# Eight tiles of x between w1 and W, masks of W on GpSimd, column sums of W on VectorE

## What was changed

The loads of x0 and x1 move from between the last w1 blocks to behind them, and x6 and x7 from behind W to in front of it. The masks of W are multiplied on GpSimd instead of VectorE. The column sums of W are no longer 32 products with a matrix of ones on TensorE within the joint f products; VectorE adds the 32 chunks up, and one product with ones follows y product 7. The statistics 0 and 1 leave the w1 stage, all squares go through one buffer, and the programs of the engines are put in a new order around it. The sparse mask and two constants load only once six blocks of w1 are used. The products of the groups stand at other chunks.

```diff
...
-            for g in range(1, NGR):
-                if (i, c) == ((6, 8), (9, 24), (13, 8))[g - 1] if g < 4 else (i, c) == (4 * g, 16):
+            for g in range(2, NGR):
+                if (i, c) == ((9, 16) if g == 2 else (13, 8) if g == 3 else (4 * g, 24)):
                     return g
             return None
 
 
+
         def group_small(g):
-            return 1 if g == 0 else 2 + g
+            return 1 + g if g < 2 else 2 + g
...
-            def w_sum(c):
-
-                if c == 0:
-                    t.wait_ge(small_ev, 2)
-                m = t.matmul(ps[7][:, :], onesb[:, :], WmT32[:, c, :],
-                             start=(c == 0), stop=(c == SC - 1))
-                if c == SC - 1:
-                    m.then_inc(small_mm, 1)
...
-                if c >= LAG:
-                    w_sum(c - LAG)
-            for c in range(SC - LAG, SC):
-                w_sum(c)
+                if c == 24:
+                    group_product(1)
             for i in range(EARLY, RC):
                 y_product(i)
+                if i == 7:
+                    t.wait_ge(accw_op, SC)
+                    t.wait_ge(small_ev, 3)
+                    t.matmul(ps[7][:, :], ones[:, :], acc[:, :],
+                             start=True, stop=True).then_inc(small_mm, 1)
                 f_product(i)
...
-            def mask(q):
-                v.wait_ge(W_ld[q % 3], 16 * (q // 3 + 1))
-                v.wait_ge(fm_ld[q % 3], 16 * (q // 3 + 1))
-                w = WmT[:, q * 2048:(q + 1) * 2048]
-                v.tensor_tensor(w, w, fms[:, (q % 3) * 2048:(q % 3 + 1) * 2048],
-                                ALU.mult).then_inc(w_mask, 1)
+            def w_accumulate(c):
+                v.wait_ge(w_mask, c // 4 + 1)
+                if c == 0:
+                    v.wait_ge(small_mm, 1)
+                    v.tensor_copy(acc[:, :], WmT32[:, 0, :]).then_inc(accw_op, 1)
+                else:
+                    v.wait_ge(accw_op, c)
+                    v.tensor_tensor(acc[:, :], acc[:, :], WmT32[:, c, :],
+                                    ALU.add).then_inc(accw_op, 1)
...
-                if b == 6:
-                    statistics(0)
-                    statistics(1)
-            statistics(2)
-            statistics(3)
+            for j in range(4):
+                statistics(j)
             group_first(0)
             statistics(4)
-            mask(0)
-            mask(1)
             statistics(5)
-            mask(2)
             group_second(0)
-            for q in range(3, NQ):
-                mask(q)
             statistics(6)
             statistics(7)
             group_first(1)
-            for i in range(4):
+            for c in range(12):
+                w_accumulate(c)
+            group_second(1)
+            for i in range(EARLY):
                 f_evacuate(i)
-            group_second(1)
-            f_evacuate(4)
-            f_evacuate(5)
+            for c in range(12, SC):
+                w_accumulate(c)
             statistics(8)
             y_evacuate(6)
-            statistics(9)
             f_evacuate(6)
             y_evacuate(7)
+            statistics(9)
+            f_evacuate(7)
             statistics(10)
-            f_evacuate(7)
             statistics(11)
             group_first(2)
...
-                if j == 2:
+                if j == 0:
                     s.wait_ge(a_mm, 32)
-                elif j >= 1:
+                else:
                     s.wait_ge(xsq_read, j)
-                s.activation(xsq(j), xt(j), AF.Square).then_inc(x_sq, 1)
+                s.activation(xsq, xt(j), AF.Square).then_inc(x_sq, 1)
...
+            def column_sums_w():
+                s.wait_ge(small_mm, 4)
+                s.activation(csW[:, :], ps[7][:, :], AF.Identity).then_inc(small_ev, 1)
...
+            for i in (2, 4):
+                prepare(i)
+                prepare(i + 1)
+                gelu(i)
+                gelu(i + 1)
+            square(8)
+            column_sums_w()
             for i in range(4):
                 prepare_w(i)
-            square(8)
-            root(1)
-            prepare(4)
-            prepare(5)
-            prepare_w(4)
-            prepare_w(5)
-            gelu(4)
-            gelu(5)
+            prepare_y(6)
+            prepare_y(7)
             square(9)
-            prepare(6)
             gelu(6)
+            for i in range(4, 8):
+                prepare_w(i)
+            gelu(7)
             square(10)
...
+            def mask(q):
+                g_.wait_ge(W_ld[q % 3], 16 * (q // 3 + 1))
+                g_.wait_ge(fm_ld[q % 3], 16 * (q // 3 + 1))
+                w = WmT[:, q * 2048:(q + 1) * 2048]
+                g_.tensor_tensor(w, w, fms[:, (q % 3) * 2048:(q % 3 + 1) * 2048],
+                                 ALU.mult).then_inc(w_mask, 1)
...
-                if n == 48:
-                    x_load(0)
-                elif n == 52:
-                    x_load(1)
-            for j in range(2, 6):
+            x_load(0)
+            g_.dma_start(out=perm[:, :], in_=perm_in[:, :]).then_inc(c_ld[2], 16)
+            for j in range(1, XS):
                 x_load(j)
+            w_load(0)
+            w_load(1)
+            w_load(2)
             for q in range(NQ):
-                w_load(q)
-            x_load(6)
-            x_load(7)
-            for i in range(4):
+                mask(q)
+                if q + 3 < NQ:
+                    w_load(q + 3)
+            for i in range(EARLY):
                 bias(i)
             for j in range(8, 8 + EARLY):
                 x_load(j)
             for i in range(4):
                 add_w(i)
                 add_gelu(i)
-            bias(4)
-            bias(5)
-            for i in (4, 5):
+            bias(6)
+            bias(7)
+            for i in range(4, 8):
                 add_w(i)
                 add_gelu(i)
-            for i in (6, 7):
-                bias(i)
-                add_w(i)
-                add_gelu(i)
-                x_load(i + 8)
+            x_load(14)
+            x_load(15)
...
+            sy.wait_ge(w1_used, 6)
+            for k in range(SC):
+                mask_load(k)
             sy.dma_start(out=b2B[:, :], in_=b2_in[:, :]).then_inc(c_ld[0], 16)
             sy.dma_start(out=diag[:, :], in_=diag_in[:, :]).then_inc(c_ld[1], 16)
-            for k in range(SC):
-                mask_load(k)
...
```

More of the change, by code:

```diff
@@ L24 @@
 NGR = RC // 4
-LAG = 12
 UB = 7
@@ L70, in build_program @@
         ones = E(nc.sbuf_tensor("ones", [128, 128], F32))
-        onesb = E(nc.sbuf_tensor("onesb", [128, 128], BF16))
         R = E(nc.sbuf_tensor("R", [128, 32], F32))
@@ L103, in build_program @@
         acc_op = sem("acc_op")
+        accw_op = sem("accw_op")
         ones_set = sem("ones_set")
-        w_mask = sem("w_mask")
         x_sum = sem("x_sum")
@@ L123, in build_program @@
         gelu_done = sem("gelu_done")
+        w_mask = sem("w_mask")
         u_a = sem("u_a")
@@ L139, in build_program @@
         fms = aux.ap().bitcast(BF16)
-        xsq_late = w1r.ap()[:, 8192:16384].bitcast(F32)
-        xsq_early = WmT.ap()[:, 0:8192].bitcast(F32)
+        xsq = w1r.ap()[:, 8192:16384].bitcast(F32)
         def xt(j):
@@ L154, in xc @@
             return xt(j).rearrange("p (h k l) -> p h k l", h=8, l=4)[:, c // 4, :, c % 4]
-        def xsq(j):
-            return xsq_early if j < 2 else xsq_late
         def x_count(j):
@@ L294, in tensor_program @@
             t.wait_ge(acc_op, SC)
-            t.wait_ge(ones_set, 2)
+            t.wait_ge(ones_set, 1)
             t.matmul(ps[7][:, :], ones[:, :], acc[:, :],
@@ L351, in squares_sum @@
                 v.wait_ge(x_sq, j + 1)
-                sums(xsq(j), S[:, 512 + (j % 4) * 128:512 + (j % 4 + 1) * 128], xsq_read)
+                sums(xsq, S[:, 512 + (j % 4) * 128:512 + (j % 4 + 1) * 128], xsq_read)
             def x_sums(j):
@@ L438, in vector_program @@
             v.memset(ones[:, :], 1.0).then_inc(ones_set, 1)
-            v.memset(onesb[:, :], 1.0).then_inc(ones_set, 1)
             for b in range(NB):
@@ L513, in prepare, with prepare_y @@
             def prepare(i):
+                prepare_y(i)
+                if i >= EARLY:
+                    prepare_w(i)
+            def prepare_y(i):
                 s.wait_ge(st_set, i // 4 + 1)
@@ L529, in prepare @@
                              scale=sti(i, SD)).then_inc(prep_b, 1)
-                if i >= EARLY:
-                    prepare_w(i)
             def prepare_w(i):
                 if i == 0:
-                    s.wait_ge(small_ev, 3)
+                    s.wait_ge(small_ev, 4)
                 if i >= 2:
@@ L546, in gelu, with column_sums_a @@
                 s.activation(ybs(i), ybs(i), AF.Gelu, scale=sti(i, RSTD)).then_inc(gelu_done, 1)
-            def column_sums(dst, n):
-                s.wait_ge(small_mm, n + 1)
-                s.activation(dst[:, :], ps[7][:, :], AF.Identity).then_inc(small_ev, 1)
```

(62 more changed lines are left out.)

## The program it belongs to

```python
# x (2, 4096, 4096); w1, w2, W (4096, 4096); b2 (4096)
xn   = (x - mean(x)) / sqrt(var(x) + 1e-5)          # over the last axis
attn = einsum('ds,td->st', w1, w2) * sparse_mask
y    = gelu(einsum('bds,st->bdt', xn, attn) + b2)   # exact gelu
f    = einsum('bsh,oh->bso', xn, W * mask)
return x + y + f
```

## The kernel as it stood

| | |
|---|---|
| time, median of 3 runs | 1211.08 us (1209.01 to 1258.91) |
| the profiled execution | 1208.43 us; span of the slowest core 1207.0 us |
| TensorE busy | 1133.7 us, 94% of the span |
| VectorE busy | 761.9 us, 63% |
| ScalarE busy | 445.0 us, 37% |
| GpSimd busy | 330.4 us, 27% |
| TensorE idle for w1 in the first 60 us / later | 27.0 us / 18.9 us |
| TensorE idle for a group's sums | 17.4 us in 0 to 620 us |

### One profiled run, no edit

The page is one execution under the profiler, slowest core; times in us unless marked ns, Lnnn a source line. Parts: engine busy times, 40 slices in busy tenths (PEclk is TensorE's granted clock), DMA queues, the critical chain, the costliest instruction groups (busy, mean ns, idle before and its releaser), DMA issues.

```text
span 1207.0 us, 14368 instructions; the slowest of 8 cores (1205.0 to 1207.0 us)
## 1 busy us (share of the span) xinstructions
PE 1133.7 (94%) x5170; PEld 569.7 (47%) x5170; DVE 761.9 (63%) x548; ACT 445.0 (37%) x376; POOL 330.4 (27%) x355
## 2 busy tenths in 40 slices
PE   3879999599998969988999999999999999999998
PEld 1334444245553535544555555555555555555554
DVE  0002122066938798797978787787979787877840
ACT  0000000112325636454463736445454637364431
POOL 2101111001035614143231514142332315141331
PEclk9989999899998989998999999999999999999999
DMA  9999999999597956483847466473838374664100
GB/s 173 173 166 197 188 186 186 181 180 160 125 198 144 165 154 112 99 156 69 163 87 154 79 130 115 96 147 63 161 76 160 75 156 82 129 116 93 44 18 27
DMA packets 45429, 156.46 MB, mean 130 GB/s; under 512 B 5296, under 2 KB 5296, under 8 KB 37168
## 3 DMA queue, kind: packets, MB, share of 16 engines
q0 software_dynamic: 22032, 113.29, 57.7%
q1 hardware_dynamic: 23328, 42.26, 10.8%
HBM read 245.74 MB, written 16.78 MB: 217 GB/s over the span
## 4 chain that ended last, share of the span: by engine, by line
PE 67%; DMA 12%; DVE 10%; issue 5%; ACT 3%; POOL 3%; DVEq 0%; POOLq 0%; ACTq 0%
PE ps L228 28%; PE ps L235 27%; PE ps L282 11%; DMA w1r<-w_in 11%; DVE S L347 7%; ACT w1r L503 2%; DMA w2T<-x_in 2%; POOL yb L663 1%; PE ps L267 1%; POOL aux L676 1%; DVE Tq L373 1%; DVE R L375 1%; DVE aux L435 0%; POOL aux L671 0%; DVE WmT L342 0%
## 5 line engine op out<-in xcount | busy, mean ns | idle before, releaser
L347 DVE TENSOR_REDUCE S<-w1r 128x128 f32<-128x4096 f32 x78 | 342.6, 4410 | 14.0 <-ACT w1r L503 14.0
L228 PE MATMUL ps<-Ab,w2T 128*128 128x512 bf16 x1024 | 226.1, 379 | 0.0
L235 PE MATMUL ps<-WmT,w2T 128*128 128x512 bf16 x960 | 214.7, 382 | 5.9 <-DVE aux L435 5.9
L282 PE MATMUL ps<-w2T,w1r 128*128 128x512 bf16 x832 | 187.6, 388 | 19.2 <-DMA w1r<-w_in 18.9
L228 PEld LDWEIGHTS ps<-Ab,w2T 128*128 128x128 bf16 x1024 | 115.9, 113 | 105.1
L326 DVE TENSOR_TENSOR Ab<-ps,aux 128x512 bf16<-128x512 f32 x32 | 20.1, 684 | 222.8 <-PE ps L282 217.7
L235 PEld LDWEIGHTS ps<-WmT,w2T 128*128 128x128 bf16 x960 | 108.4, 114 | 105.6 <-issue 9.0
L676 POOL TENSOR_TENSOR aux<-aux,yb 128x512 f32<-128x512 f32 x64 | 81.4, 1272 | 248.1 <-ACT yb L546 246.0
L663 POOL TENSOR_TENSOR yb<-yb,tb 128x512 f32<-128x512 f32 x64 | 81.3, 1271 | 247.2 <-ACT tb L528 245.9
L503 ACT ACTIVATE w1r<-w2T 128x4096 f32<-128x4096 bf16 x32 | 115.9, 3623 | 84.8 <-DVE S L347 64.6
L347 DVE TENSOR_REDUCE S<-w2T 128x128 f32<-128x4096 bf16 x32 | 141.2, 4412 | 0.0
(11 more groups left out here) (64 smaller groups left out, 862.3 us busy)
## 6 DMA issues: line engine op xcount, KB each, us to landing
w1r<-w_in POOLq DMA_DIRECT2D x64, 512.0 KB, 24.0
w2T<-x_in POOLq DMA_DIRECT2D x32, 1024.0 KB, 11.4
xi<-x_in POOLq DMA_DIRECT2D x16, 1024.0 KB, 13.5
w1r<-x_in POOLq DMA_DIRECT2D x16, 1024.0 KB, 11.6
aux<-xres_in SPq DMA_DIRECT2D x64, 256.0 KB, 6.7
out_t<-aux SPq DMA_DIRECT2D x64, 256.0 KB, 7.3
aux<-sm_in SPq DMA_DIRECT2D x32, 256.0 KB, 15.6
w2T<-w_in POOLq DMA_DIRECT2D x8, 512.0 KB, 31.7
```

Source lines behind the costliest of these rows:

```text
L228: m = t.matmul(unit_bank(y_unit(i))[:, :], xc(i, c), Ab32[:, c, :], start=(c == 0), stop=(c == SC - 1))
L235: m = t.matmul(unit_bank(f_unit(i))[:, :], xc(i, c), WmT32[:, c, :], start=(c == 0), stop=(c == SC - 1))
L282: i = t.matmul(ps[(b % 2) * 4 + j][:, :], w1s[:, n % 8, dd, j * 128:(j + 1) * 128], w2T32[:, d, :], start=(d == 0), stop=(d == SC - 1))
L347: v.tensor_reduce(dst, src.rearrange("p (h k l) -> p k h l", h=8, l=4), AX.XY, ALU.add).then_inc(read, 1)
```

## On the chip

Slower: a run takes 2.0% more time than it did.

The changed kernel takes 1233.84 us (median of 4 executions, 1233.21 to 1234.08), against 1210.05 us before (median of 4, 1208.76 to 1258.91): a ratio of 1.0199, 95% interval 1.0179 to 1.0219. Many executions, of the kernel before as well, had cores at a lower clock than the others: the ratio leaves out the one of 1258.91 us, every time in the experiments is the median of executions without such cores, every row is from a core at its usual clock, and by this measure the kernel before takes 1209.1 us.

A forecast was written before the change was run, and what follows sets the result against it. VectorE's statistics chain, only moved, was taken as the bound: group 2 7 us later, 1.7 us returned by later group products, summed as +4 us, less 0 to 10 us for earlier statistics; predicted 1210 us, range 1192 to 1228.

The forecast's parts named there:

- the position of group 2's sums: VectorE's sums for statistics 8 to 11: forecast at about 449 us, 7 us later than before.
- the price of GpSimd's masks for VectorE: Masks moved to GpSimd: the forecast gave them a time on GpSimd but no cost on VectorE.
- the residual of tile 6: Load needed before f6 is evacuated: the forecast had no term for it.
- The w1 stage ends about 12 us earlier, near 268 us: End of product A: two x tiles, 2.1 MB or 11.7 us at 179 GB/s, leave the w1 stream.
- The joint f products end where they ended, near 370 us: First six f products on TensorE: no gain, as W loads behind eight x tiles, 8.4 MB or 47 us.
- Where the early end of the w1 stage goes: Between w1 stage and f products: about 12 us gained, but the first six f products still end near 370 us.
- csW exists only after y product 7, near 391 us: Column sums of W in the new order: ready near 391 us, with GpSimd's additions and the evacuations following.
- Evacuation of y6 near 406 us and of f6 near 418 us: After csW: four pairs of GpSimd additions, 1.27 us each, precede y6's evacuation; three more pairs precede f6's.
- A mask takes perhaps 5 us: One mask on GpSimd: about 5 us, estimated from 1.27 us for 512 elements; the pace of the W loads.
- The 32 products taken from TensorE give nothing: W sum products leaving TensorE: 7 us less work, but in front of a wait, so no gain.
- Group products that come 8 chunks later return 1.7 us: Later places of the group products on TensorE: a gain of 1.7 us.
- The way to 1185 us: Strongest opposing case: VectorE catches up by group 3, most of TensorE's 20 us idle goes; over 2% faster had chance 0.12.

## Looking back

### Why the prediction was wrong

I forecast 1210 us, in a range of 1192 to 1228 us, and the kernel takes 1233.8 us. The step that failed is the position of group 2's sums (the row statistics of tiles 8 to 11), which I put at 449 us and which stand at 468.7 us; 442.2 us before. Three terms of it were wrong: csW, the column sums of W that every output needs, which I took from TensorE's order at 391 us without adding up VectorE's queue (it came at 405.9 us); the price of GpSimd's masks for VectorE, which was in the sum at nothing (9.9 us, with the bias additions behind them); and the residual of tile 6, which f6 waits for and which I had left out (5 us). The rest held: the end stands 763 us behind these sums in the changed kernel and 765 us in the kernel before, and with 449 us in that place the sum would have been 1212 us of span. My own adding up was loose as well: group 2 later by 7 us less the 1.7 us of the later group products is 5.3 us, and not the 4 us that I wrote, a slip that changes nothing.

**The main cause** is that VectorE adds up W, a copy and 31 additions that take 28.6 us, just where its statistics and GpSimd's work on the first six tiles hang on it. With the column sums back on TensorE, as 32 products behind the joint f products, VectorE's additions taken out, and ScalarE's copy of csW put ahead of the square of x8, the kernel took 1214.5 us, 19.3 of the 24.7 us less. The loss comes in two ways. The first twelve chunks of W, 9.9 us, stand ahead of the second half of group 1's statistics (tiles 4 to 7). So GpSimd's bias additions go on only at 377.1 us (365.2 us before), and the loads of x8 to x13, behind six tiles' biases instead of four, start at 391.7 us (370.6 us before), while the DMA engines idle. With that half put first and all additions kept, the kernel took 1224.4 us; with only these loads put ahead of the last two tiles' biases and the square root of group 1 put later on ScalarE, 1223.1 us. And csW is copied at 405.9 us instead of 371.5 us.

**The second cause** is the masks on GpSimd. With each cut to 64 of 2048 columns the kernel took 1223.3 us, 10.5 us less. The price is paid by VectorE: group 1's sums came 9.6 us earlier without them. Of its short operations there, two stand still until the mask beside them ends, 7.3 us more than their free time (a four-column one took 4.47 us instead of 0.16 us), and three are held by bias additions that come late behind the masks, 2.6 us. Both parts undone at once gave 1205.0 us, 28.8 us less, so the two losses add and are more than the 24.7 us. The second part is priced against no masks at all; the masks back on VectorE alone, where they took 10.5 us before, were not run.

Point by point:

- *The w1 stage ends about 12 us earlier, near 268 us.* Right, and a little low: the last product of A ends at 264.9 us, 15.8 us earlier (280.7 us), and x0 costs a wait of 2.4 us, not the 6 to 8 us that I had allowed.
- *The joint f products end where they ended, near 370 us, because W comes behind eight tiles of x.* The number was right, by luck: the first product behind them starts at 373.3 us (371.2 us before). W's place was not what held them there: with the masks cut and the same order of loads they ended at 361.2 us, after a first wait of 4.2 us. The masks had delayed them by 12 us, through their own time and through group 1's sums, for which TensorE waits 5.4 us in the middle of these products.
- *Where the early end of the w1 stage goes.* Of 15.8 us no more than 4.1 us reach the end even with both costs undone. There the joint f products end 10.1 us earlier than before (361.1 us), but the 32 products with ones now stand behind them and not among them, and csW comes at 370.8 us, against 371.5 us. Then f6 is evacuated 13.0 us earlier than before (404.6 against 417.7 us), f7 10.3 us (418.9 against 429.1 us). But VectorE has four reductions, 17.4 us, behind f7, where the kernel before had two, and f7 itself hangs on the residual of tile 7, for which GpSimd waits 11.2 us, so that group 2's sums come only 1.6 us earlier.
- *csW exists only after y product 7, near 391 us.* Wrong by 15 us. I took TensorE's order for the limit. TensorE waits there 6.4 us for the additions, which end at 400.3 us: I had not summed VectorE's queue, in which an addition took 0.87 us among the first 11 and 1.10 us among the last 20, where 0.79 us is its time with GpSimd quiet. ScalarE then copies csW only behind the square of x8, whose load came late, at 405.9 us.
- *Evacuation of y6 near 406 us and of f6 near 418 us.* They came at 419.5 and 436.7 us. Four pairs of GpSimd additions in between were sized rightly (1.27 us each). What I left out is that f6 needs the residual of tile 6, whose place in SBUF is free only when tile 0 has been stored: 12.3 us for the store and 11.1 us for the load, with six x loads in front. With x10 to x13 held back for it the kernel took 1228.8 us in the median (two of seven executions stayed at 1234 us), so this link alone is worth 5 us.
- *A mask takes perhaps 5 us.* It takes 4.09 us. The price on GpSimd was nearly right; that VectorE would pay for it was missing from the sum.
- *The 32 products taken from TensorE give nothing, as they stand in front of a wait.* Right: with them back, TensorE still waited 17.6 us for group 2.
- *Group products that come 8 chunks later return 1.7 us.* Right: the end follows group 2 by 763.0 us instead of 764.8 us.
- *The way to 1185 us: VectorE catches up by group 3, and TensorE's idle time goes.* It did not: TensorE's idle time for group sums grew from 17.4 to 44.3 us, and groups 3 and 4 stood about 26 us later than before (520.7 and 573.8 us, against 494.7 and 547.7 us), like group 2.

The holding of VectorE agrees with a rule. The Trainium skill, "SBUF — State Buffer", section "SBUF: two separate sides", says that GpSimd and those VectorE operations that read two SBUF tensors or run in a two-port mode share one pair of ports, which whoever starts first keeps for its whole instruction. The trace agrees: the held operations are a tensor_scalar, casts and tensor_tensors with both inputs in SBUF, they end with the GpSimd instruction, and the reductions beside them keep their 4.41 us. One thing the trace does not bear out: the operation of 4.47 us starts 0.35 us before the mask, while GpSimd issues a DMA, and is held by it all the same.

### What to carry to other kernels

Before moving work off a matmul engine that waits further on, find the engine that ends this wait and add up its whole queue in program order, with every buffer that its releases pass through; here one number, the time of one group's sums, told the span of eight kernels to about 2 us. An operation given to an idle GpSimd is not free for VectorE: look in VectorE's timeline for tiny operations that last as long as GpSimd's large ones. A stage that ends earlier is worth only what the links behind it let through; here, of 15.8 us, 4.1 us with both costs undone and nothing as the change was made.

### What the runs showed of the hardware

- A 128x4 operation of VectorE took 3.15 and 4.47 us beside a GpSimd mask of 4.1 us, against 0.17 and 0.16 us free; a reduction of 128x96 to 128x8 in the same place took 0.25 us in both kernels.
- When both engines issue short tensor_tensors they slow each other: VectorE's addition of 128x512 takes 1.10 us on average (22.08 us for 20) with GpSimd's biases beside the first 14 us of them, and 0.79 us (15.79 us for 20) without them, and a bias addition of GpSimd takes up to 1.73 us instead of 1.27 us.
- The mask of 128x2048 in bf16 takes 4.09 us on GpSimd and 1.33 us on average on VectorE (1.22 to 2.11), a factor of 3.1.
